# Cross-attention on 32-row score matmuls in place of stacked 97-row operands, in a fused attention and feed-forward kernel

**Trace summary.** The page is one execution under the profiler, slowest core; times in us unless marked ns, Lnnn a source line. Parts: engine busy times, 40 slices in busy tenths (PEclk is TensorE's granted clock), DMA queues, the critical chain, the costliest instruction groups (busy, mean ns, idle before and its releaser), DMA issues.

```text
span 1160.5 us, 19757 instructions
## 1 busy us (share of the span) xinstructions
PE 1096.6 (94%) x7292; PEld 859.3 (74%) x7292; DVE 825.9 (71%) x1714; ACT 644.8 (56%) x1178; POOL 284.1 (24%) x304
## 2 busy tenths in 40 slices
PE   4767999999999999999999999999999999999997
PEld 2445877777777777777777777787777777777775
DVE  5796677777777776777777677677777777777653
ACT  3355455666555556655555666555566655555642
POOL 6483121222122112212211221222122212212211
PEclk8877999999999999999999999999999999999999
DMA  6932333222333331233333223333322233333210
GB/s 226 219 99 47 74 92 92 75 56 54 92 92 92 92 89 55 51 82 92 92 92 92 66 53 68 92 92 92 92 76 53 56 92 92 92 92 84 56 45 36
DMA packets 35550, 98.01 MB, mean 84 GB/s; under 512 B 9344, under 2 KB 10368, under 8 KB 35072
## 3 DMA queue, kind: packets, MB, share of 16 engines
q1 hardware_dynamic: 30992, 80.51, 26.5%
q10 hardware_dynamic: 4464, 16.25, 5.5%
HBM read 25.96 MB, written 16.78 MB: 37 GB/s over the span
## 4 chain that ended last, share of the span: by engine, by line
PE 76%; DVE 15%; ACT 3%; DMA 2%; issue 2%; POOL 1%; SPq 0%; POOLq 0%; ACTq 0%
PE gen L846 51%; PE values_sums L896 9%; PE scores L886 6%; DVE att_t L731 6%; PE gen L964 5%; PE scores L947 2%; PE values_sums L947 2%; DVE att L740 2%; DVE att_t L727 2%; DVE rden L744 2%; ACT rden L503 1%; DMA xres<-in_x_dram 1%; DVE att L748 1%; ACT rden L498 1%; DMA kstack<-att_t 1%
## 5 line engine op out<-in xcount | busy, mean ns | idle before, releaser
L511 ACT ACTIVATE squares<-gen 128x512 f32<-128x512 f32 x128 | 76.5, 598 | 343.1 <-PE gen L846 339.7
L846 PE MATMUL gen<-wo,att_t 128*128 128x512 f32 x768 | 193.9, 401 | 16.8 <-DVE att_t L731 16.8
L846 PEld LDWEIGHTS gen<-xt,wq 128*128 128x128 f32 x1536 | 186.0, 188 | 26.3 <-issue 26.3
L846 PE MATMUL gen<-xt,wq 128*128 128x256 f32 x1536 | 199.1, 285 | 0.0
L846 PE MATMUL gen<-wsin,xt 128*128 128x512 f32 x768 | 196.4, 399 | 0.0
L846 PE MATMUL gen<-wcos,xt 128*128 128x512 f32 x768 | 189.9, 396 | 2.5 <-DVE xt L718 1.7
L846 PEld LDWEIGHTS gen<-wo,att_t 128*128 128x128 f32 x768 | 142.6, 189 | 55.0 <-DVE att_t L731 20.7
L419 POOL TENSOR_TENSOR xres<-xres,squares 128x512 f32<-128x512 f32 x62 | 83.8, 1373 | 388.5 <-ACT squares L559 388.5
L846 PEld LDWEIGHTS gen<-wcos,xt 128*128 128x128 f32 x768 | 144.0, 188 | 38.2 <-DVE xt L718 2.0
L846 PEld LDWEIGHTS gen<-wsin,xt 128*128 128x128 f32 x768 | 140.0, 188 | 30.1
L493 ACT ACTIVATE probs<-scores 128x512 f32<-128x512 f32 x256 | 139.0, 599 | 18.4 <-PE scores L886 17.9
(11 more groups left out here) (107 smaller groups left out, 1476.8 us busy)
## 6 DMA issues: line engine op xcount, KB each, us to landing
qstack<-qt SPq DMA_DIRECT2D x384, 128.0 KB, 5.0
xres<-in_x_dram ACTq DMA_DIRECT2D x31, 512.0 KB, 6.2
out_dram<-xres SPq DMA_DIRECT2D x31, 512.0 KB, 2.9
kstack<-att_t SPq DMA_DIRECT2D x8, 256.0 KB, 9.0
probs<-in_L_xattn_w_q_dram SPq DMA_DIRECT2D x1, 1024.0 KB, 7.2
probs<-in_L_xattn_w_o_dram SPq DMA_DIRECT2D x1, 1024.0 KB, 5.5
kstack<-xt SPq DMA_DIRECT2D x4, 256.0 KB, 10.1
probs<-in_ctx_dram SPq DMA_DIRECT2D x1, 768.0 KB, 4.6
```

Source lines behind the costliest of these rows:

```text
L511: act.activation(sq_imag if u % 2 else sq_real[:, u // 2], gen[:, FFN_BANK[u], :], ACT.Square).then_inc(sq_done, 1)
L846: last = pe.matmul(out_, left(a, f), right(b, f), start=(f == 0 and n == 0), stop=(f == FT - 1 and n == 2))
```

**Timings so far.**

- median of 3 runs: 1160.04 us (1159.07 to 1160.74)
- profiled execution, its own time: 1162.34 us
- span of its profile: 1160.5 us
- TensorE (PE) busy: 1096.6 us, 94%, 7292 matmuls
- TensorE weight loads (PEld): 859.3 us
- VectorE (DVE) busy: 825.9 us, 71%
- ScalarE (ACT) busy: 644.8 us, 56%; 80.2 us of it fills `kmask`
- GpSimd (POOL) busy: 284.1 us, 24%
- DMA moved: 98.01 MB, 35550 packets
- mean granted TensorE clock: 0.98 of full speed

**Task.**

```python
h = layernorm(x)
q = h @ w_q + b_q; k = ctx @ w_k + b_k; v = ctx @ w_v + b_v      # 16 heads of 32
weights = softmax(einsum('bqhd,bkhd->bhqk', q, k) / sqrt(32))
x = x + einsum('bhqk,bkhd->bqhd', weights, v).reshape(B, L, 512) @ w_o + b_o
h = layernorm(x)
real = h @ cos(theta + theta_noise); imag = h @ sin(phi + phi_noise)
out = x + sqrt(real * real + imag * imag)
```

**Modification.** The queries stay in `qt`, now with two buffers by the tile's parity, and the keys in `kt`; the stacks, the mask, their DMAs and copies are gone. A head's scores are four matmuls of 32 rows (three products and the maximum, picked by a one-hot operand `pick`), the four heads of a group on the four row strips of TensorE and in four banks of PSUM. The maxima come from 32-row matmuls of 128 columns in the same manner. The input has six slots, loaded by SyncE, the squares two buffers. The dense products are put between the steps of the attention. The start's order changes too: the values' products, the angle reductions and the loads stand elsewhere. Cut to its core (`feed_forward`, `output_projection` and `values` compute what they did; VectorE's and GpSimd's orders are left out):

```diff
-Q_BANK, WO_BANK, FFN_BANK, MAXT_BANK, TR1_BANK, TR2_BANK = (0, 1), (2, 3), (0, 1, 3, 2), 2, (0, 1), (0, 3)
+HEAD_BANK = 4
+VALUES_BANK = (2, 3)
+Q_BANK = (0, 4)
+WO_BANK = (2, 3)
+FFN_BANK = (1, 1, 1, 0)
+TR1_BANK = (2, 3)
+TR2_BANK = (1, 2)
+MAXT_BANK = 4
...
-                def pair_scores(tile, k):
-                    g, j0 = k // 2, 2 * (k % 2)
...
-                    for i in range(2):
-                        last = pe.matmul(scores[:, k % 2, i], kstack[0:KROWS, j0 + i, g, tile.batch],
-                                         qstack[0:KROWS, j0 + i, g], start=True, stop=True)
+                def scores(h):
+                    if h == 0:
+                        wait(pe, negmax_ready, s, 1, 1)
+                        wait(pe, q_ready, s, 2, 2)
+                    else:
+                        wait(pe, exp_done, s, HALVES * HG, HG)
+                    for i in range(2):
+                        g = 2 * h + i
+                        for n in range(4):
+                            for j in range(HG):
+                                head = slice(HD * j, HD * (j + 1))
+                                if n < 3:
+                                    a, b = ((0, 0), (0, 1), (1, 0))[n]
+                                    left, right = kt[head, a, g, s.batch], qt[head, s.parity, b, g]
+                                else:
+                                    some = slice(HD * j, HD * j + NG)
+                                    left, right = pick[some, g], negmax[some]
+                                last = pe.matmul(bank[:, HEAD_BANK + j, T * i:T * (i + 1)], left, right,
+                                                 start=(n == 0), stop=(n == 3), tile_position=(HD * j, 0))
                     last.then_inc(st_mm, 1)
...
-                        pe.matmul(smax_bank(i), qt[:, 0, g, P * w:P * (w + 1)],
-                                  kmask[:, g].rearrange("p j k -> p (j k)"), start=True, stop=True).then_inc(smax_mm, 1)
+                        for j in range(HG):
+                            head = slice(HD * j, HD * (j + 1))
+                            last = pe.matmul(bank[:, HEAD_BANK + j, LK * g:LK * (g + 1)],
+                                             qt[head, q_tile.parity, 0, g, P * w:P * (w + 1)],
+                                             kt[head, 0, g, q_tile.batch], start=True, stop=True,
+                                             tile_position=(HD * j, 0))
+                    last.then_inc(smax_mm, 1)
```

More of the change, by code:

```diff
@@ L89, in chunk, with slot, parity @@
         return self.c // NB
+    @property
+    def slot(self):
+        return self.c % NX
+    @property
+    def parity(self):
+        return self.c % 2
 def wait(eng, sem, tile, per, n):
@@ L215, in xattn_ffn @@
         trig_lo = sem("trig_lo")
-        x_loaded = [sem(f"x_loaded{b}") for b in range(NB)]
-        out_stored = [sem(f"out_stored{b}") for b in range(NB)]
+        x_loaded = [sem(f"x_loaded{b}") for b in range(NX)]
+        out_stored = [sem(f"out_stored{b}") for b in range(NX)]
         bn_done = sem("bn_done")
@@ L296, in _, with load_angle, load_x @@
         def _(sp):
+            def load_angle(c):
+                angle, noise, _, f = angle_source(c)
+                if ANGLE_BUFFER[c] in ANGLE_BUFFER[:c]:
+                    last_there = max(i for i in range(c) if ANGLE_BUFFER[i] == ANGLE_BUFFER[c])
+                    sp.wait_ge(trig_lo, last_there + 1)
+                for i, w in enumerate((angle, noise)):
+                    sp.dma_start(angle_in[c][:, i], w[P * f:P * (f + 1), :]).then_inc(angle_loaded[c], 16)
+            def load_x(t):
+                if t.c >= NX:
+                    sp.wait_ge(out_stored[t.slot], 16 * (t.c // NX))
+                sp.dma_start(xres[:, t.slot], x_tiles[t.batch, t.chunk]).then_inc(x_loaded[t.slot], 16)
@@ L311, in _ @@
[L311 to L321, removed]
@@ L323, in step @@
-            def step(s):
-                new, done, load = s + 1, s + -2, s + 2
+            load_x(Tile(1))
+            for c in (1, 2, 3, 4):
+                load_angle(c)
+            sp.wait_ge(ctxt_mm, CT)
+            sp.dma_start(w_in[1], rows(w_o)).then_inc(w_loaded[1], 16)
+            load_angle(5)
+            load_angle(6)
+            sp.wait_ge(v_mm, NB)
+            load_x(Tile(2))
+            def step(s):
+                done, load = s + -2, s + 3
+                if is_step(s, 0):
+                    sp.wait_ge(trig_lo, 3)
+                    load_x(load)
+                    load_angle(7)
+                elif is_step(s, 1):
+                    sp.wait_ge(trig_lo, ANGLE_TILES)
+                    load_x(load)
+                elif s.c > 1 and load.exists:
+                    load_x(load)
@@ L331, in step @@
                     wait(sp, result_ready, done, SUB, SUB)
[L332 to L357, removed]
+                    sp.dma_start(out_tiles[done.batch, done.chunk], xres[:, done.slot]).then_inc(out_stored[done.slot], 16)
@@ L359, in _ @@
             steps(step)
-            for b in range(NB):
-                stores = NT // NB + (SUB - 1 if b == NB - 1 else 0)
+            for b in range(NX):
+                stores = len(range(b, NT, NX)) + (SUB - 1 if b == (NT - 1) % NX else 0)
                 sp.wait_ge(out_stored[b], 16 * stores)
@@ L414, in inverse_deviation @@
                     pool.tensor_tensor(rstd[:, r], vareps[:, r], minus_half[:, r], ALU.pow).then_inc(rstd_ready, 1)
[L416 to L420, removed]
                 if is_step(s, FIRST):
                     add_noise(0)
[L423 to L429, removed]
+                if t1.exists:
+                    inverse_deviation(t1, 0, stats1_ready, vareps1_ready, rstd1_ready, xn1_ready)
                     if is_step(s, FIRST):
@@ L433, in step @@
                         pool.wait_ge(rows_loaded, 32)
-                    wait(pool, xn1_ready, new, 1, 1)
+                    wait(pool, xn1_ready, t1, 1, 1)
                     for w in range(SUB):
-                        last = pool.tensor_tensor(xres[:, new.batch, w], xres[:, new.batch, w], bo_row[:], ALU.add)
+                        last = pool.tensor_tensor(xres[:, t1.slot, w], xres[:, t1.slot, w], bo_row[:], ALU.add)
                     last.then_inc(xb_ready, 1)
@@ L440, in step @@
                     add_noise(3)
+                if is_step(s, FIRST + 1):
                     add_noise(4)
-                    reduce_angle(4, v_sb[:, NB - 1])
-                if is_step(s, FIRST + 1):
+                    reduce_angle(4, angle_part[:])
+                    add_noise(5)
+                if done.exists and not is_step(done, NT - 1):
+                    wait(pool, root_ready, done, SUB, SUB)
+                    for w in range(SUB):
+                        pool.tensor_tensor(xres[:, done.slot, w], xres[:, done.slot, w], sq_real[:, done.parity, w],
+                                           ALU.add).then_inc(result_ready, 1)
+                if is_step(s, 0):
                     pool.wait_ge(v_mm, NB)
@@ L452, in _ @@
         def _(act):
-            for c in range(CT):
-                act.wait_ge(ctxt_mm, c + 1)
-                act.activation(ctx_t[c], gen[:, c, :], ACT.Copy).then_inc(ctxt_ready, 1)
             def trig(c):
@@ L490, in exps @@
                 def exps(tile, k):
-                    wait(act, st_mm, tile, PAIRS, k + 1)
-                    wait(act, pv_mm, tile, NG, k // 2 - 1)
-                    act.activation(probs[:, k % 4], scores[:, k % 2], ACT.Exp, scale=SCALE).then_inc(exp_done, 1)
+                    h, j = k // HG, k % HG
+                    wait(act, st_mm, tile, HALVES, h + 1)
+                    wait(act, pv_mm, tile, NG, 2 * h + 2 - NG)
+                    act.activation(probs[:, h, j].rearrange("p i t -> p (i t)"), bank[:, HEAD_BANK + j], ACT.Exp,
+                                   scale=SCALE).then_inc(exp_done, 1)
                 def log_sums(g):
@@ L516, in last_roots, with transposed_hi @@
                     wait(act, sum_ready, ffn, SUB, w + 1)
-                    act.activation(sq_real[:, w], sq_real[:, w], ACT.Sqrt).then_inc(root_ready, 1)
-                def transposed_hi(tile, xt, banks, done, ready, parts=(0, 1)):
-                    for k in parts:
+                    act.activation(sq_real[:, ffn.parity, w], sq_real[:, ffn.parity, w], ACT.Sqrt).then_inc(root_ready, 1)
+                def transposed_hi(tile, xt, banks, done, ready):
+                    for k in range(2):
@@ new lines, in step @@
+                if s.exists:
+                    exps(s, 4)
+                    exps(s, 5)
+                    log_sums(0)
+                    inverse_sums(0)
+                    exps(s, 6)
+                    exps(s, 7)
+                    log_sums(1)
+                    inverse_sums(1)
+                if ffn.exists:
+                    if is_step(ffn, 0):
+                        act.wait_ge(trig_lo, ANGLE_TILES)
+                    square(0)
+                if s.exists:
```

(163 more changed lines are left out.)

494 lines of the change are left out of this document (177 added, 317 removed).

**After the run.** Change in run time: -1.4%.

The kernel after takes 1143.06 us (median, 1142.37 to 1143.14), the kernel before 1159.55 us beside it: the ratio is 0.9856, 95% interval 0.9839 to 0.9873, 16.5 us less.

The account below looks back on a forecast made before the run. TensorE was taken to bound the kernel: per step 3.8 us out, about 4.0 in, 0.5 of changes against 0.5 of wait, nearly zero; with 6 us off the start it forecast 1156 us, range 1118 to 1205.

Parts of the forecast that it names:

- new matmuls: TensorE's 32-row matmuls per step: scores 1.9 to 3.4 us, maxima 0.8 to 2.0 us, about 4.0 us in all.
- old ones: Matmuls removed from each step: sixteen 97-row score matmuls, 1.9 us, and eight 512-column maximum matmuls, another 1.9 us.
- changes of tiling: TensorE switching tile shapes between matmuls: about five more a step at 0.2 us for one, estimated 0.5 us a step.
- 0.5 of wait: TensorE's wait for the last rounded attention part, about 0.5 us a step, removed by dense products between the attention's steps.
- 6 us less in the start: Start: part of the 11.3 us split-key wait and of the stacking behind it goes, taken as 6 us.
- the strongest way to slower: Scores: four row strips overlap only half, a set takes 0.24 us, 3.8 instead of 1.9 us a step, about 1205 us.

**Why the prediction was right on the direction and too small.**

It forecast 1156 us (1118 to 1205), a little faster; it is 1143.06 us, inside the range, with a gain of 16.5 us against 4. A step was to take 4.0 us of new matmuls for 3.8 of old ones and 0.5 of changes of tiling, less 0.5 of wait. That is 0.2 us more, 6.4 us in 32 tiles, and with 6 us less in the start about 1160 us: the 1156 lies below its own terms. Measured, a step takes 0.85 us less: 0.78 is the wait, and 0.07 all of the new matmuls with their changes, which it had at 0.7 us more. Over 29 steps that is 30 us better than its terms. It is partly luck that the total came as near as it did: misses of the other sign, 6 us in the start and 5 in the end, took back a third of these 30 us, and the range is 87 us wide.

**The main cause.** The change gains because TensorE no longer waits for the last part of the attention ahead of the output projection, and the order of the matmuls does that, not their new size. From the end of the last values to the last split part, the chain through ScalarE and VectorE takes 5.0 us before (620.12 to 625.11) and 5.1 us after (613.32 to 618.38). Before, 4.5 us of queries stand beside it; after, 6.5 us of queries, feed-forward and maxima do. The kernel before, with nothing changed but that the projection waits for the last group only ahead of the three matmuls that read it, took 1137.98 us: the whole gain and 5 us more, without any of the rebuilt attention, and with the 98.01 MB of DMA and the 80.2 us of mask copies still there. In the rebuilt kernel, with the projection's first half put right behind the queries, so that only 3.1 us of matmuls stand beside the chain, TensorE waited 2.0 us a step and the time was 1229.09 us. This is how the chain went through the engines in a step of the kernel before (start us, us, what):

```profile
619.25 0.39 ACT rden L498
...
619.66 0.42 ACT rden L503
...
622.94 0.35 DVE att L748
...
623.31 0.30 DVE att_t L727
...
623.64 1.48 DVE att_t L731
```

And this is what stands beside it in the kernel after, from the queries to the projection, with the last split part (start us, us, what):

```profile
613.32 3.13 PE L768 MATMUL bank<-xt,wq 128*128 128x256 f32 x24
617.95 0.43 DVE L671 TENSOR_TENSOR att_t<-att,att_t 128x256 fp32r<-128x256 f32 x1
619.86 5.88 PE L768 MATMUL bank<-wo,att_t 128*128 128x512 f32 x24
```

Why the chain before is long enough to be waited for shows in its last piece, 1.48 us, where the split ahead of it takes 0.42. GpSimd's two additions start just before it:

```profile
622.52 0.42 DVE L731 TENSOR_TENSOR att_t<-att,att_t 128x256 fp32r<-128x256 f32 x1
623.54 2.71 POOL L419 TENSOR_TENSOR xres<-xres,squares 128x512 f32<-128x512 f32 x2 [12.59 <-ACT squares L559]
```

Of the 128 such splits in the trace before, 33 take over 0.7 us, and all 33 lie beside work of GpSimd; none of the 95 short ones does. By an estimate from these rows, a last split of 0.42 us would end at 624.06, ahead of the queries (4.33 us without the wait, to 624.45), and the wait would be gone with GpSimd's additions moved alone. No run tried that.

**The wait's price was too low.** The prediction put the wait at 0.5 us a step, from the idle column (16.8 us in 30 waits). It was worth 0.78 us: 33.58 us a step with it, 32.80 without. The queries and the projection around the wait took 0.3 us less once nothing waited (5.05 us less the idle 0.51 against 4.33, and 2.90 against 2.81), and the idle column doesn't hold that part. The Trainium skill, page "Perfetto Trace Analysis", section "Tensor Engine Instruction (MATMUL, LD_WEIGHTS)", says that the profiler estimates a matmul's end instead of seeing the array drain; the trace agrees, with 0.51 us idle for 0.8 us lost.

**The new matmuls nearly cancel.** The prediction expected four 32-row matmuls side by side to cost about what one full-height one does, or up to nearly twice that (0.12 to 0.21 us), with some cost for changing the tiling. The kind was right and the size too high, as TensorE's timeline of the kernel after shows (start us, us, what):

```profile
606.02 0.52 PE L813 MATMUL bank<-qt,kt 32*128 32x256 f32 x12
606.38 0.28 PE L813 MATMUL bank<-negmax,pick 4*128 4x256 f32 x4
```

Twelve take 0.36 us from their start to the next one's, 0.12 us for each set of four, where one 97-row matmul took 0.117. The strips overlap nearly fully: it had summed with the middle of its range and got the low end. So the strongest way to slower (half the overlap, 1205 us) didn't come. With the maxima alone in the old size the rebuilt kernel took 1155.76 us, so the new ones save 12.7 us; with the scores alone in one full-height matmul a head, which leaves out the low parts and the maximum, it took 1124.58 us, so the 32-row scores cost 18.5 us. Both hold what the changes of tiling cost. A dense product with the values on both sides takes 3.00 us instead of 2.80, its first and its last matmul 0.10 us longer each (0.34 and 0.33 us to the next start instead of 0.23). The prediction had 0.5 us a step for five more changes, though it had read 0.2 us for one; the dense products of a step took 22.78 us in the kernel before without its wait, 23.56 after, 0.78 us more, and the transposes took 0.26 us more, 0.09 of it for wider transposes of the maxima; the values gained 0.28 us by standing two and two. The Trainium skill, page "TensorEngine Tiling (Array Packing)", section "Key Properties", says that changing the tiling mode drains TensorE; these 0.1 us on either side of a change agree. All told a step is 32.73 us in the rebuilt kernel and 32.80 in the old one without its wait.

**The start: expected 6 us less, got nothing.** The wait of 11.3 us for the split keys fell to 1.6, but the second tile's last transposes come at 141.61 us, before at 141.38. GpSimd holds the start: it reduces two angle blocks ahead of the first tile's second normalisation, until 102 us, and TensorE waits 7.8 us at 104. With nine of ten steps of GpSimd's three reductions left out the kernel took 1131.21 us and that point came at 128.20 us. The prediction said that the trigonometry still has to be done and yet took off 6 us; it looked at the wait that it removed and not at GpSimd's queue, which then held TensorE.

**The end was not in the sum.** Behind the 31st tile's last transposes it takes 50.4 us instead of 45.3: the last tile has no queries to put between its scores, so TensorE waits 2.2 us for the exponentials, and behind this wait the granted clock is 0.50 (1.2 of 2.4 GHz) from 1095.8 to 1099.2 us and eight matmuls of the values take 1.08 us instead of 0.61:

```profile
1095.18 0.64 PE L813 MATMUL bank<-qt,kt 32*128 32x256 f32 x12 [2.17 <-ACT probs L459]
```

TensorE's waits in this stretch are 6.1 us in all, before 3.4, and its busy time 39.1 us, before 36.7. That is the 5 us. Against the old kernel with the finer wait the rebuilt one is 5.1 us longer by the medians. In the two traces it is 8.2: 5.0 in the end and 5.3 in the start, less 2.1 in the steps. How much of the start's 5.3 belongs to the kernels stays open, since that trace is of the fastest execution, 3 us under its median.

**What to carry to other kernels.**

Compare the length of a chain through the other engines with the matmuls that stand in its shadow; here 5.0 us against 4.5 cost 22 us in 32 tiles, and a wait put ahead of the three matmuls that need it, in place of twelve, was worth more than a rebuilt attention. Where one piece of such a chain takes three times its usual length, look what runs beside it before moving matmuls. Read a short wait of TensorE from start to start of the matmuls around it, and not from the idle column. Before a rebuild is credited, try its parts in the old kernel: new shapes that save in one place and cost in another may leave only the order.

**What was not expected.**

Waits of 2 us in each step of 35 us cost more than their length: in some steps the granted clock fell behind the wait, and twelve matmuls of 512 columns took 4.30 us instead of 3.06. In the two kernels whose order was undone the mean clock was 0.96, in the kernel after 0.98, and their times came 14 and 31 us above what was expected, though the waits were as long as expected. With the projection put right behind the queries (1229.09 us), 17 of the 28 steps between the second tile's projection and the 30th's have the full clock and take 34.9 us, about 2.2 more than after, of which 2.0 is the wait and 0.2 what it costs around it; in the other 11 the clock falls to its lower level for a while, and they take 36.4 us, 1.5 more, 17 us in all. With the feed-forward product moved behind the values (1241.27 us), 15 of the 28 take 35.2 us, and the 13 in which the clock falls take 36.6 to 38.1, 22 us more in all. So nearly all of the 14 us, and most of the 31, is the clock. The waits of 0.5 us in the kernel before brought no such fall: its clock is 1.00 from the second tile to the 31st.
